# Sorting three batches apart from the fourth, and interleaving their expert steps with the last attention unit

**Profiler page.** How to read it: one execution, slowest core, us unless ns; L and a number is a source line. 1 busy time by engine, 2 the same in 40 slices (tenths; PEclk the granted TensorE clock), 3 DMA queues, 4 the chain that set the end, 5 groups by cost and what they waited for, 6 DMA issues and landing times.

```text
span 1560.1 us, 23177 instructions
## 1 busy us (share of the span) xinstructions
PE 1061.1 (68%) x8870; PEld 523.8 (34%) x8871; DVE 1091.3 (70%) x1369; ACT 1090.9 (70%) x521; POOL 1050.7 (67%) x285
## 2 busy tenths in 40 slices
PE   4239943656768878777877876977877746512994
PEld 4126631112223323323323322432322324411663
DVE  6514457777897898987988889789789873231444
ACT  2114423999999999989989999998999932011442
POOL 0443312999899899889979989988989900034332
PEclk9999975999999899999999999989989977555997
DMA  9111151000343235137037136134324505751114
GB/s 300 30 51 49 51 202 43 1 1 1 109 77 87 81 76 116 56 68 149 1 109 123 40 109 108 55 109 76 88 75 77 120 0 138 164 165 50 52 47 130
DMA packets 130078, 132.03 MB, mean 85 GB/s; under 512 B 74297, under 2 KB 109506, under 8 KB 128706
## 3 DMA queue, kind: packets, MB, share of 16 engines
q1 hardware_dynamic: 125378, 121.24, 31.3%
q0 software_dynamic: 4608, 9.48, 1.8%
HBM read 75.83 MB, written 54.86 MB: 84 GB/s over the span
## 4 chain that ended last, share of the span: by engine, by line
POOL 44%; PE 17%; issue 17%; ACT 13%; DVE 8%; DMA 2%; POOLq 0%; SPq 0%; DVEq 0%; ACTq 0%
POOL A L474 40%; ACT A L546 6%; PE CT L1055 5%; ACT A L552 5%; PE ACC L1070 4%; POOL sorted_tokens L448 4%; PE ACC L1063 2%; PE ACC L1110 1%; DVE A L846 1%; DVE X L817 1%; PE MX L1050 1%; DVE LT L683 1%; DVE A L678 1%; PE CT L1027 1%; DVE RD L916 1%
## 5 line engine op out<-in xcount | busy, mean ns | idle before, releaser
L474 POOL TENSOR_TENSOR A<-DPAD 128x4092 f32<-128x4092 f32 (+5 forms) x96 | 691.8, 7226 | 70.7 <-PE ACC L1110 69.9
L846 DVE SCALAR_TENSOR_TENSOR A<-SPAD,PCOL,CT 128x1022 f32<-128x1022 f32 (+15 forms) x504 | 596.9, 1246 | 49.8 <-PE ACC L1110 49.5
L1110 PE MATMUL ACC<-A,WSEL 128*32 128x512 f32 (+15 forms) x4032 | 501.4, 613 | 187.0 <-ACT A L546 155.6
L546 ACT ACTIVATE A<-A,BDMG 128x3072 f32<-128x3072 f32 (+15 forms) x128 | 456.1, 3564 | 18.7 <-POOL A L474 17.9
L552 ACT ACTIVATE A<-A 128x3072 f32<-128x3072 f32 (+15 forms) x128 | 444.4, 3472 | 23.1 <-DVE A L846 23.1
L1110 PEld LDWEIGHTS ACC<-A,WSEL 128*32 128x32 f32 x4032 | 113.7, 111 | 462.9 <-issue 216.4
L474 POOL TENSOR_TENSOR A<-DPAD,DNOW 128x3072 f32<-128x3072 f32 (+3 forms) x32 | 218.4, 6824 | 57.3 <-DVE DPAD L830 49.8
L523 ACT ACTIVATE A<-A 128x512 f32<-128x512 f32 x80 | 50.4, 630 | 232.9 <-DVE A L801 231.6
L457 POOL DMA_INDIRECT expert_outputs<-A x80 | 77.4, 967 | 150.6 <-DVE A L809 146.5
L448 POOL DMA_INDIRECT sorted_tokens<-LT,A x64 | 62.1, 970 | 167.3 <-issue 126.3
L795 DVE TENSOR_SCALAR A<-MX,COLS 128x128 f32<-128x128 f32 x80 | 28.1, 351 | 129.4 <-PE MX L1050 88.0
(11 more groups left out here) (158 smaller groups left out, 1131.3 us busy)
## 6 DMA issues: line engine op xcount, KB each, us to landing
R<-band SPq DMA_DIRECT2D x32, 1024.0 KB, 7.8
exponentials<-LT SPq DMA_DIRECT2D x8, 2080.0 KB, 6.4
R<-exponentials SPq DMA_DIRECT2D x8, 2048.0 KB, 12.5
band<-R SPq DMA_DIRECT2D x128, 128.0 KB, 6.2
sorted_tokens<-R SPq DMA_DIRECT2D x2, 2580.0 KB, 11.8
A<-sorted_tokens SPq DMA_DIRECT2D x80, 64.5 KB, 1.8
R<-in_L_ffn_W_dram SPq DMA_DIRECT2D x2, 2048.0 KB, 11.8
R<-in_L_ffn_W_dram SPq DMA_DIRECT2D x16, 256.0 KB, 6.7
```

Of the source, the lines that this page charges most:

```text
L474: pool.tensor_tensor(DQ[m % 2][:, 0:n, lo:T], one, other, ALU.subtract).then_inc(diff_d, 1)
L546: act.activation(quad, quad, ACT.Gelu, bias=BDMG[:, :], scale=-1.0 if negated(m) else 1.0).then_inc(gelu_d, 1)
L846: last = dve.scalar_tensor_tensor(BQ[m % 2][:, i, lo:T], SPAD[:, PAD - back:PAD - back + T - lo], PCOL[:, HORIZON - 1 - j:HORIZON - j], SP ...
L1110: last = pe.matmul(sums[32 * q:32 * q + 32, cols], WSEL[:, kind, k, :], src, start=(k == 0), stop=(k == 3), tile_position=(0, 32 * q), ski ...
```

**Starting point.**

| | us |
|---|---|
| median of three runs | 1565.19 |
| lowest and highest | 1559.44, 1566.25 |
| profiled execution, its own time | 1561.93 |
| profiled execution, span | 1560.1 |
| TensorE busy | 1061.1 (68%) |
| VectorE busy | 1091.3 (70%) |
| ScalarE busy | 1090.9 (70%) |
| GpSimd busy | 1050.7 (67%) |

**Computes.**

```python
x = L0_attn_x                                  # (4, 1024, 128) fp32
x = x + 0.5 * ffn(layernorm(x))
x = x + attn(layernorm(x))
x = x + 0.5 * ffn(layernorm(x))

def ffn(x):                                    # E = 8 experts, F = 512
    xn = x * rsqrt(mean(x * x) + 1e-6) * rms_w
    scores = softmax(xn @ gate_w.T)
    top1_idx, top1_score = argmax(scores), max(scores)
    for e in range(E):                         # a token keeps its own expert's row
        ye = silu(xn @ W1[e] + b1[e]) @ W2[e] + b2[e]
        out = where(top1_idx == e, ye, out)
    return out * top1_score

def attn(x):                                   # 16 heads, a window of 64 keys
    disp, val = x @ W_disp, x @ W_val          # strain = disp of a key - disp of the query
    logits = gelu(strain @ W_strain + rel_emb @ W_pos) @ W_bond \
             - 10 * sigmoid(gelu(strain @ W_dmg + b_dmg) @ W_dmg_out + b_dmg_out)
    return (softmax(logits) @ val) @ W_cproj
```

**Patch.** The second expert run becomes two sorted groups: batches 0 to 2 (24 tiles of tokens in 32 sorted tiles) and batch 3 (8 tiles of tokens in 16), one behind the other in the same DRAM buffer, 48 steps in all instead of 40. The first group is routed and scattered before the skewed blocks of the last attention unit are turned. Its steps are unrolled in the program, and the remaining work of the last unit, then batch 3's norm, gate and routing, are placed between steps at fixed numbers. Batch 3's scatters stand on GpSimd behind 27 output scatters. Three batches' outputs are added at step 43. The weights of the second run go to tiles that the attention no longer uses, and are loaded before the last unit's skewing; the last unit's exponentials go ahead of the norms on ScalarE; its last two band reads have buffers of their own. In both expert runs the matmul by W1 now stands ahead of the next tile's transpose; in the second run two PSUM tiles are single-buffered. The diff, cut:

```diff
+    EARLY = TILES - TB
+    FIRST = (0, 0, EARLY)
+    COUNT = (TILES, EARLY, TB)
+    SORTED = (TILES + E, TILES + 2 * E)
+    ROWS0 = (0, 0, EARLY + E)
+    NUMERATORS, CPROJ = (6, 10), (8, 12)
+    ADD_X, NORM, TURN, GATE, SHIFT, RANK, ROUTE = (9, 13), 14, 16, 17, 18, 20, 21
+    SCATTER_LATE = 27
+    ADD_EARLY = 43
...
+        XT = [[MX[k][:, 0:P] for k in range(2)], [ACC[1][:, 0:P]] * 2]
+        DOWN = [[ACC[1][:, k * BANK:k * BANK + D] for k in range(2)], [ACC[1][:, BANK:BANK + D]] * 2]
+        DEPTH = (2, 1)
...
@@ SyncE @@
-            for v in range(UNITS):
-                bands(v, v % 2)
-            sp.wait_ge(num_done, 4 * UNITS)
-            sp.wait_ge(x_added, 2 * UNITS)
-            load_experts()
-            sorted_tiles(1)
+            for v in range(UNITS - 1):
+                skew(v, v % 2)
+                bands(v)
+            sp.wait_ge(d_used, QUADS * UNITS)
+            load_experts(1)
+            skew(UNITS - 1, 1)
+            sp.wait_ge(v_done, UNITS)
+            sp.wait_ge(diff_d, QUADS * UNITS)
+            load_biases(1)
+            bands(UNITS - 1)
+            sp.wait_ge(scattered, 16 * (TILES + EARLY))
+            for n in range(SORTED[1]):
+                if n == EARLY + E:
+                    sp.wait_ge(scattered, 16 * 2 * TILES)
+                if n == SORTED[1] - UNROLL:
+                    for b in range(B - 1):
...
+                        load_outputs(1, b)
+                if n >= UNROLL:
+                    sp.wait_ge(y_stored[n % 4], 16 * ((SORTED[0] + n - UNROLL) // 4 + 1))
+                load_tile(1, n // UNROLL, n % UNROLL)
+            for b in range(B - 1):
                 store(b)
...
+            load_outputs(1, B - 1)
+            store(B - 1)
...
@@ GpSimd @@
             scatter(1)
-            outputs(1)
+            outputs(1, 0, SCATTER_LATE)
+            scatter(2)
+            outputs(1, SCATTER_LATE, SORTED[1])
...
@@ VectorE, after the norms of batches 0 to 2 @@
             route(1)
-            experts(1)
-            for b in range(B):
-                add_outputs(1, b)
+            for m in range(3, 10):
+                task(m, 0, UNITS - 1, B - 1)
+            for c in range(-2, SORTED[1] + 1):
+                expert(1, 0, c, held)
+                for half in range(2):
+                    if c == NUMERATORS[half] + 1:
+                        out_rows(UNITS - 1, half)
+                    if c == ADD_X[half]:
+                        add_x(UNITS - 1, B - 1, half)
+                if c == ADD_X[1]:
+                    norm_centre(2, B - 1)
+                if c == NORM:
+                    norm_scale(2, B - 1, True)
...
+                if c == ADD_EARLY:
+                    for b in range(B - 1):
+                        add_outputs(1, b)
+            add_outputs(1, B - 1)
...
@@ TensorE @@
-            GATES = {4: 0, 6: 1, 8: 2}
-            for m in range(QUADS):
+            for m in range(5):
                 piece(m, 0, UNITS - 1, B - 1)
-                if m in GATES:
-                    gate(1, GATES[m])
-            gate(1, B - 1)
-            ffn(1)
+            for b in range(B - 1):
+                gate(1, b)
+            ranks(1)
+            for m in range(5, 10):
+                piece(m, 0, UNITS - 1, B - 1)
+            for c in range(-2, SORTED[1] + 1):
+                if c == EARLY + E - 1:
+                    pe.wait_ge(eid_ready, 3)
+                expert(1, 0, c, held)
+                for half in range(2):
+                    if c == NUMERATORS[half]:
+                        numerators(UNITS - 1, 2 * half)
+                        numerators(UNITS - 1, 2 * half + 1)
+                    if c == CPROJ[half]:
+                        cproj(UNITS - 1, 1, half)
+                if c == TURN:
+                    turn(2, B - 1)
+                if c == GATE:
+                    gate_matmuls(1, B - 1, 2)
+                if c == RANK:
+                    ranks(2)
```

More of the change, by code:

```diff
@@ L86, in prog @@
         BW = [bw.rearrange("p i (h c) -> p i h c", h=HH) for bw in BWF]
+        LTS_BW = [R[:, i * 2 * HH * BANDW:(i + 1) * 2 * HH * BANDW].rearrange("p (i c) -> p i c", i=2)
+                  for i in range(2)]
         VGAP = 48
@@ L278, in later @@
             if ph > 0 or not isinstance(i, int) or UNROLL * i + c - back >= 0:
-                engine.wait_ge(sem_name, ph * SORTED + UNROLL * i + c - back + 1)
+                engine.wait_ge(sem_name, ph * SORTED[0] + UNROLL * i + c - back + 1)
         def slots(engine, slot):
@@ L291, in slots, with inside, experts_of @@
                         slot(i, c, held)
-        def inside(i, c):
-            return not isinstance(i, int) or 0 <= UNROLL * i + c < SORTED
-        def experts_of(engine, i, c, held):
+        def inside(ph, i, c):
+            return not isinstance(i, int) or 0 <= UNROLL * i + c < SORTED[ph]
+        def experts_of(engine, ph, i, c, held):
             for t in (c + 1, c - 1):
-                if inside(i, t) and t not in held:
+                if inside(ph, i, t) and t not in held:
                     held[t] = engine.value_load(EID[0:1, bass.ds(UNROLL * i + t, 1)], min_val=0, max_val=E - 1)
@@ L437, in _, with scatter @@
                       ).then_inc(spare_ready, 1)
[L439 to L447, removed]
+            def scatter(g):
+                if g < 2:
+                    pool.wait_ge(norm_ready, 2 * B * g + 1)
+                    pool.iota(UID[:, :, D:D + 1].bitcast(i32), [[P, TILES]], base=0, channel_multiplier=1
+                              ).then_inc(numbered, 1)
+                    pool.wait_ge(numbered, g + 1)
+                    pool.wait_ge(xs_cleared, 16 * (g + 1))
+                pool.wait_ge(route_ready, g + 1)
+                for n in range(FIRST[g], FIRST[g] + COUNT[g]):
                     pool.indirect_dma_start(
@@ L450, in scatter, with outputs @@
                         in_=UID[:, n, :], in_offset=None).then_inc(scattered, 16)
-            def outputs(ph):
-                for t in range(SORTED):
-                    pool.wait_ge(y_ready, SORTED * ph + t + 1)
+            def outputs(ph, first, last):
+                for t in range(first, last):
+                    pool.wait_ge(y_ready, SORTED[0] * ph + t + 1)
                     pool.indirect_dma_start(
@@ L512, in evacuate, with gate_exponentials, silu @@
                     act.wait_ge(gate_logits, B * ph + b - 1)
[L513 to L529, removed]
+                if ph == 1 and b == B - 1:
+                    for half in range(2):
+                        last = act.activation(UT[1][b % 2][:, half * BANK:(half + 1) * BANK], MX[half][:, :], ACT.Copy)
+                    last.then_inc(u_evacuated, 1)
+                else:
+                    act.activation(UT[ph][b % 2], ACC[b % 2][:, :], ACT.Copy).then_inc(u_evacuated, 1)
+            def gate_exponentials(g):
+                act.wait_ge(gate_shifted, g + 1)
+                act.activation(GT[g][1], GT[g][0], ACT.Exp).then_inc(gate_exp, 1)
+            def silu(ph, i, c, held):
+                if inside(ph, i, c + 1):
+                    later(biased, act, ph, i, c + 1, 0)
+                    later(h_turned, act, ph, i, c + 1, 2)
+                    act.activation(HS_[ph][(c + 1) % 2], HB[(c + 1) % 2], ACT.Silu).then_inc(silu_done, 1)
+                if inside(ph, i, c):
+                    later(h_turned, act, ph, i, c, 0)
+                    later(down_done, act, ph, i, c, 2)
+                    act.activation(HST[ph][c % 2], ACC[0][:, (c % 2) * BANK:(c % 2 + 1) * BANK], ACT.Copy
+                                   ).then_inc(ht_ready, 1)
             norm(0, lambda b: evacuate(0, b))
-            ffn(0)
+            gate_exponentials(0)
+            slots(act, lambda i, c, held: silu(0, i, c, held))
             act.wait_ge(consts_ready, 1)
@@ new lines, in route_pick @@
+            def route_pick(g):
+                n, cols, gt = COUNT[g], slice(FIRST[g], FIRST[g] + COUNT[g]), GT[g]
+                rstep(dve.tensor_scalar(gt[2], gt[0], 0.0, -16.0, ALU.is_ge, ALU.mult))
+                rstep(dve.tensor_tensor(gt[2], gt[2], COL[:, 0:E].unsqueeze(1).broadcast_to([P, n, E]), ALU.add))
+                rstep(dve.tensor_reduce(STAT[:, 1, cols], gt[2], AX.X, ALU.min))
+                dve.tensor_tensor(gt[3], gt[2], spread(STAT[:, 1, cols], n), ALU.is_equal).then_inc(onehot_ready, 1)
+                dve.wait_ge(onehot_ready, g + 1)
@@ new lines, in route_score, with route_sums @@
+            def route_score(g):
+                cols, gt = slice(FIRST[g], FIRST[g] + COUNT[g]), GT[g]
+                dve.wait_ge(gate_exp, g + 1)
+                rstep(dve.tensor_reduce(STAT[:, 2, cols], gt[1], AX.X, ALU.add))
+                rstep(dve.reciprocal(STAT[:, 3, cols], STAT[:, 2, cols]))
+                rstep(dve.tensor_scalar(SCORE[:, cols], STAT[:, 3, cols], 0.5, None, ALU.mult))
+            def route_sums(g):
+                n, gt = COUNT[g], GT[g]
```

(154 more changed lines are left out.)

289 lines of the change are left out of this document (109 added, 180 removed).

**Estimate beforehand.** The prediction took the last 300 us, where engines idle in turn before late routing, scatters and expert steps, as the bound: 83 - 22 - 12 - 22 + 7 = 34 us off 1565, about 1531 us, between 1510 and 1558.

**Effect.** The edit saved 0.55% of the run time.

The changed kernel takes 1555.61 us (median of five, 1552.24 to 1558.36) against 1565.95 for the kernel before beside it: ratio 0.9945, 95% interval 0.9924 to 0.9967, about 10 us less by the medians and 9 by the ratio. The forecast was 34 us less.

The account below looks back on a forecast made before the run.

Parts of the forecast that it names:

- price for the steps (56 us): Stretch of expert steps: 22 us for eight more steps, 12 for batch 3's numerators, projection and gate, 22 of stalls.
- a start that was 83 us earlier: Start of the second run's expert steps: near 1349 us instead of 1432, after earlier routing and scatters of batches 0 to 2.
- a tile load some 5 more, so the steps begin near 1349: Before the expert steps: positions at 1313 us, 24 scatters taking 31 us, then a tile load of some 5 us.
- I estimate their logits at 1300: Routing of batches 0 to 2, following their normalisation at 1290: logits at 1300 us, positions 13 us later at 1313.
- at 2.78 us each: Expert steps of the second run: 48 instead of 40, at 2.78 us each, costing 22 us more.
- 22 us of stalls: Between the steps: batch 3's norm and routing in bursts on VectorE, and eight late scatters tile 32 waits for, cost 22 us.
- so about 12 us at full clock: Batch 3's numerators, projection and gate between the steps: 19 us of TensorE at clock 0.50 before, about 12 us now.
- The end behind the last step, 12 us: After the last step: shrinks from 19 us to about 12, only batch 3 left to load, add and store; 7 back.
- The rival, a granted clock held at 0.50 for half of the steps: Stalls hold TensorE at 1.2 GHz for 24 steps, adding 62 us, about 1593 us; slower by over 0.5% had chance 0.07.

**Why the prediction was wrong.**

The direction was right and the gain was too large by 24 us: 34 us forecast, 10 measured. The measured 1555.6 us lies inside the stated range of 1510 to 1558, near its slow end.

All stretches here are counted from one row that both kernels have, VectorE's addition of the last attention logits; it came 4.9 us later in the profile of the changed kernel.

**Main cause of the measured outcome.** The change wins 61.6 us by starting the expert steps earlier and gives 60.0 of them back between the first step and the last output, because it has eight more steps and puts batch 3's attention, norm, routing and additions between them; 6.8 us are won at the end. The forecast had nearly the same price for the steps (56 us), but a start that was 83 us earlier. The start is what failed.

**The step that failed: "a tile load some 5 more, so the steps begin near 1349".** That distance came from the kernel before, where the last scatter and the first multiplication by W1 lie 5.5 us apart and no other transfers run beside them. After the change the scatters run beside the band writes and reads of the last attention unit, and the same distance is 23.1 us (1352.7 to 1375.75). With the scatters themselves, 29.3 us from the first issue to the last, this makes 52.4 us where the forecast had 31 and 5, so the steps begin 16 us later by this alone. Two things fill it. The scattered rows land late: a scatter takes 8.7 us to land (the median) instead of 2.3. And the tile loads stand on SyncE behind the band transfers, whose last issue is at 1369.5. Moving the first loads ahead of the last two band reads brought the first multiplication 4.6 us forward, no more, for the rows had not landed; with most of the band writes left out as well it came 19.0 us forward, and from the last scatter's issue to the first load it was 2.3 us again, as in the kernel before. With both, the kernel took 1536.4 us (0.9835 of the kernel before; the second half of batch 3's heads is not computed in it), by the two ratios 17 us less than the changed kernel: these two waits are most of the 24 us that were missing. Whether the band writes themselves held the rows or the band reads that came later because of them is open.

The Trainium skill, page "DMA: Bandwidth & Descriptors", section "Issuing engines are not separate DMA queues", says that transfers started by the scalar, sync or gpsimd engine run on the same 16 DMA engines and interleave, whichever engine started them. This case's trace agrees: scatters from GpSimd landed in 8.7 us beside SyncE's band transfers, and with most band writes left out the last of them could be read 2.3 us after its issue.

**"I estimate their logits at 1300".** The routing of batches 0 to 2 began at 1312, of which 4.9 us are the later start of the stretch and 7 are a miss. Most of it was ScalarE's order: the copy of batch 0's turned tile stood behind the last norm work of all three batches, so the first gate waited 7.0 us on TensorE and began at 1295.3. The granted clock was 0.63 in the stretch from 1285 to 1312 that holds this pause, and each of the three gates took 3.58 us; in the kernel that copies batch 0's tile earlier the first gate ran 1.1 us behind the transposes and took 1.95 us. That copy order brought the routing forward by 5.9 us and the end by 3.7.

**48 steps instead of 40 "at 2.78 us each", and "22 us of stalls".** Both sizes were wrong and cancelled, which was luck. A step without company takes 2.4 us; the 2.78 held the filling of the pipeline and the longer steps of the loop before. The 22 us were for the norm and routing of batch 3 and the wait for its late scatters; these measured 10.6, 6.0 and 11.6, together 28 us. The additions of three batches' outputs stood in no term: they were taken out of the end and cost 8.4 us between the last steps. The stretch was forecast at 167 us and measured at 169. That the stalls are paid in the end was shown for two: putting the late scatters three outputs earlier shortened the steps by 8.3 us and brought the end 6.5 us forward, and moving the additions behind the last step shortened the steps by 8.7 us and brought the kernel to 0.9883 of the one before. Norm and routing between the steps were only read, not taken away.

**Numerators, projection and gate of batch 3, 19 us at granted clock 0.50, "so about 12 us at full clock".** About right: numerators and projection lengthened the steps by 10.1 us; the gate is in the 10.6 us of the norm.

**The end behind the last step, 12 us.** Right: 12.1.

**The rival, a granted clock held at 0.50 for half of the steps.** It did not happen: the mean over all steps was 0.90.

**What to carry to other kernels.**

A distance read in one trace holds for the traffic that ran beside it. Here scatters that were moved beside the short-row band transfers landed in 8.7 us instead of 2.3, and the loads that followed them stood behind those transfers in the same queue: price both before counting the time won. Where pieces are put between the steps of a pipeline two tiles deep, count each burst as its whole length on the engine that it blocks, as the 24 additions were paid here (6.6 us on VectorE, 8.7 us of the steps), and place it rather where that engine waits anyway.

**What the runs showed of the hardware.**

Transfers started by two engines slowed one another: 24 scatters of 64.5 KB ran beside 16 band writes of 128 KB in rows of 256 bytes and the band reads of 1 MB. In that stretch the scatters took 8.7 us to land (2.3 alone) and the band writes 10.8 (7.8 in the kernel before, with no scatters beside them). With most of the writes left out the rows of the last scatter were there in 2.3 us, and the band reads, two of them now earlier than the last scatters and two later, landed in 6.4 us instead of 11.1.

TensorE's clock fell between the steps too: the granted clock was 1.00 from 1385 to 1427 us, with the numerators in it, and 0.74 from 1427 to 1440, where TensorE paused for 1.9 and 2.8 us at batch 3's norm.
